# The cross query projection as three rounded 32-bit passes instead of one single-precision product

**Trace summary.** One profiled execution on the slowest core, in us unless ns is written; L12 is line 12 of the kernel. 1 busy time (PEld: TensorE's weight loads), 2 busy tenths in 40 slices (PEclk: granted clock), 3 DMA queues, 4 the chain that ended last, 5 costly groups with the idle time before them and its releaser, 6 DMA issues.

```text
span 240.2 us, 6856 instructions
## 1 busy us (share of the span) xinstructions
PE 229.3 (95%) x2242; PEld 203.9 (85%) x2242; DVE 191.3 (80%) x945; ACT 164.7 (69%) x546; POOL 92.3 (38%) x151
## 2 busy tenths in 40 slices
PE   6996999999999999999999999999899999999991
PEld 6895897987887878978868868798899999999991
DVE  2795589987889889898988877897999755766885
ACT  3766759998989897989999999597447333332000
POOL 4345966828716392245635760302310000100111
PEclk9999999999999999999999999999999999999998
DMA  6999100000000000000000000000000000000000
GB/s 195 368 343 410 45 4 0 3 1 4 0 4 3 0 4 1 3 0 4 1 3 1 3 0 5 0 3 0 4 0 0 3 1 3 1 25 0 22 25 23
DMA packets 6723, 9.10 MB, mean 38 GB/s; under 512 B 1056, under 2 KB 5280, under 8 KB 6304
## 3 DMA queue, kind: packets, MB, share of 16 engines
q1 hardware_dynamic: 4176, 7.09, 8.2%
q10 hardware_dynamic: 2512, 1.57, 2.3%
HBM read 8.14 MB, written 0.52 MB: 36 GB/s over the span
## 4 chain that ended last, share of the span: by engine, by line
PE 83%; DVE 3%; SPq 3%; DMA 3%; issue 3%; POOL 3%; ACT 0%; POOLq 0%; DVEq 0%; ACTq 0%
PE bank L1417 12%; PE bank L1903 11%; PE bank L1329 9%; PE bank L1330 8%; PE bank L1331 8%; PE bank L1426 6%; PE bank L1402 6%; PE bank L1467 6%; PE bank L1435 3%; PE bank L1411 3%; DMA router_sb<-in_routerT 3%; PE bank L1442 1%; POOL probs_s L289 1%; PE bank L1359 1%; PE bank L1357 1%
## 5 line engine op out<-in xcount | busy, mean ns | idle before, releaser
L487 ACT ACTIVATE probs_s<-masked_s,nmax_s 128x128 f32<-128x128 f32 x128 | 49.8, 394 | 1.7 <-PE bank L1417 1.7
L289 POOL TENSOR_TENSOR probs_s<-probs_s,rec_sum_s 128x512 f32<-128x512 f32 x32 | 33.7, 1055 | 42.4 <-DVE rec_sum_s L788 42.4
L490 ACT ACTIVATE probs_c<-masked_c,nmax_c 128x128 f32<-128x128 f32 x128 | 40.6, 394 | 1.1 <-DVE nmax_c L781 1.1
L548 ACT ACTIVATE silu<-bank 128x256 f32<-128x256 f32 x54 | 20.0, 384 | 30.0 <-PE bank L1331 27.8
L1329 PE MATMUL bank<-ctx_hi,gu_hi 128*128 128x256 f32 x128 | 38.3, 300 | 0.0
L1330 PE MATMUL bank<-ctx_lo,gu_hi 128*128 128x256 f32 x128 | 35.7, 279 | 0.0
L1331 PE MATMUL bank<-ctx_hi,gu_lo 128*128 128x256 f32 x128 | 35.7, 279 | 0.0
L781 DVE CUSTOM_DVE_ANT_0 masked_c<-bank,mask_add 128x128 f32<-128x128 f32 x128 | 29.0, 286 | 2.3 <-PE bank L1411 1.2
L781 DVE CUSTOM_DVE_ANT_0 masked_s<-bank,causal 128x128 f32<-128x128 f32 x128 | 28.9, 285 | 2.1 <-PE bank L1402 1.6
L466 POOL TENSOR_TENSOR mv<-mv,minus_half 128x1 f32<-128x1 f32 x8 | 4.4, 548 | 58.3 <-DVE mv L1298 58.1
L1329 PEld LDWEIGHTS bank<-ctx_hi,gu_hi 128*128 128x128 f32 x128 | 24.4, 190 | 0.8 <-ACT oc_sb L539 0.8
(11 more groups left out here) (159 smaller groups left out, 573.9 us busy)
## 6 DMA issues: line engine op xcount, KB each, us to landing
raw<-in_gateT SPq DMA_DIRECT2D x1, 1024.0 KB, 9.4
raw<-in_upT SPq DMA_DIRECT2D x1, 1024.0 KB, 11.7
down_sb<-in_down SPq DMA_DIRECT2D x1, 1024.0 KB, 14.4
raw<-in_wvT SPq DMA_DIRECT2D x1, 512.0 KB, 6.2
ctxT_all<-in_ctxT SPq DMA_DIRECT2D x1, 512.0 KB, 7.5
masked_c<-in_mask ACTq DMA_DIRECT2D x1, 512.0 KB, 7.9
x_tok<-in_x ACTq DMA_DIRECT2D x1, 512.0 KB, 18.4
wo_sb<-in_woT SPq DMA_DIRECT2D x1, 512.0 KB, 8.3
```

The source lines that it names most:

```text
L289: pool.tensor_tensor(probs_s[:, g % 2], probs_s[:, g % 2], spread(rec_sum_s[:, 4 * g:4 * g + 4], 2, S), ALU.mult).then_inc(normed[g], 1)
L487: last = act.activation(probs_s[:, g % 2, i, :], masked_s[:, g % 2, i, :], ACT.Exp, scale=-1.0, bias=nmax_s[:, h:h + 1], accum_out=rsum_s[ ...
L490: last = act.activation(probs_c[:, g % 2, i, :], masked_c[:, g % 2, i, :], ACT.Exp, scale=-1.0, bias=nmax_c[:, h:h + 1])
L548: act.activation(silu[:, i % NS, :], g, ACT.Silu).then_inc(silued, 1)
```

**Timings so far.**

- median of three runs: 241.64 us
- profiled execution: 241.99 us
- its span: 240.2 us
- TensorE matmul busy: 229.3 us (95%)
- VectorE busy: 191.3 us (80%)
- ScalarE busy: 164.7 us (69%)
- GpSimd busy: 92.3 us (38%)
- share of TensorE in the chain that ended last: 83%
- mean granted TensorE clock, as a share of full speed: 0.996

**Task.**

```python
def _L0_xattn_ref(q, k, v, mask, Wq, bq, ...):      # H = 16 heads of DK = 8
    qh = _split_heads(q @ Wq.T + bq, B, S)
    kh = _split_heads(k @ Wk.T + bk, B, S)
    vh = _split_heads(v @ Wv.T + bv, B, S)
    scores = jnp.einsum('bhqd,bhkd->bhqk', qh, kh) / np.sqrt(DK)
    scores = jnp.where(mask[:, None, :, :] == 0, NEG, scores)
    attn = jax.nn.softmax(scores, axis=-1)
...
x = _layernorm(x + _L0_attn_ref(x, ...), axis=-1)
x = _layernorm(x + _L0_xattn_ref(x, ctx_1024, ctx_1024, ...), axis=-1)
x = _layernorm(x + _L0_ffn_ref(x, ...), axis=-1)
```

**Change tried.** The query weights are split once into a rounded high part and the remainder (`cwq_hi`, `cwq_lo`), on GpSimd, after the four `normalise` steps of the first sequence. For each sequence VectorE writes x1T in two steps: a rounded copy, and the difference of the bank and that copy. The projection becomes three passes of 128 columns: high by high, high by low, low by high.

```diff
+        cwq_hi = sb("cwq_hi", [P, D], F32R)
+        cwq_lo = sb("cwq_lo", [P, D], F32R)
...
-        x1T = sb("x1T", [P, S])
+        x1T = sb("x1T", [P, 2, S], F32R)
...
+            def split_cwq():
+                pool.wait_ge(cwq_ready, 1)
+                pool.tensor_copy(cwq_hi[:], cwq_nat[:]).then_inc(cwq_ready, 1)
+                pool.wait_ge(cwq_ready, 2)
+                pool.tensor_tensor(cwq_lo[:], cwq_nat[:], cwq_hi[:].bitcast(F32), ALU.subtract).then_inc(cwq_ready, 1)
...
             normalise(3, 0)
+            split_cwq()
             own_k(0)
...
             def evac_x1T(n, b):
                 dve.wait_ge(x1T_ps, n + 1)
                 wait(dve, cq_proj, n)
-                dve.tensor_copy(x1T[:], b[:, 0:S]).then_inc(x1T_evac, 1)
+                dve.tensor_copy(x1T[:, 0], b[:, 0:S]).then_inc(x1T_high, 1)
+                dve.wait_ge(x1T_high, n + 1)
+                dve.tensor_tensor(x1T[:, 1], b[:, 0:S], x1T[:, 0].bitcast(F32), ALU.subtract).then_inc(x1T_evac, 1)
...
             def project_qc(n, b):
                 pe.wait_ge(x1T_evac, n + 1)
                 if n == 0:
-                    pe.wait_ge(cwq_ready, 1)
-                pe.matmul(b[:, 0:S], cwq_nat[:], x1T[:], start=True, stop=True).then_inc(cq_proj, 1)
+                    pe.wait_ge(cwq_ready, 3)
+                split_product(b[:, 0:S], (cwq_hi[:], cwq_lo[:]), (x1T[:, 0], x1T[:, 1])).then_inc(cq_proj, 1)
```

More of the change, by code:

```diff
@@ L209, in build_decoder @@
         (wo_s, res1_done, stat1_done, aggr1_done, var1_done, pow1_done, x1_ready, x1bo_done,
-         x1T_ps, x1T_evac, cq_proj, cq_evac) = [sem(n) for n in (
+         x1T_ps, x1T_high, x1T_evac, cq_proj, cq_evac) = [sem(n) for n in (
              "wo_s res1_done stat1_done aggr1_done var1_done pow1_done x1_ready x1bo_done "
-             "x1T_ps x1T_evac cq_proj cq_evac").split()]
+             "x1T_ps x1T_high x1T_evac cq_proj cq_evac").split()]
         (oc_evac, oct_ps, rec_c, ccat_done, ccatT_ps, ccatT_evac, wo_c, res2_done, stat2_done, aggr2_done, var2_done, pow2_done,
```

**Effect.** Run time went up by 0.85%.

The kernel took 243.52 us (median of four runs, 243.23 to 243.9) against 241.5 us for the kernel before on the same chip: a ratio of 1.0085, with a 95% interval of 1.007 to 1.01. That is 2.0 us slower (1.7 to 2.4).

A forecast was written before the change was run, and what follows sets the result against it. TensorE was taken to bound the kernel where the change acts. Passes 0.9 plus waits 0.9 us, less about 0.3 swallowed by other waits: 241.6 + 1.5 = 243.1 us, range 241.7 to 245.2.

The forecast's parts named there:

- The price of a pass: TensorE projection: three rounded 128-column passes take 0.33 us against 0.22, +0.11 for each of eight sequences, +0.9 us in all.
- The wait for the low part: Projection waits for x1T, about 0.3 us later: nearly all of it in each of the last two sequences, 0.9 us in all.
- The added work on VectorE: Eight subtraction steps, 2.6 us of work on VectorE, busy 80% of the span: fits into idle time, adds nothing.
- Other waits that swallow some: Over the whole kernel, other waits swallow about 0.3 us of the 1.8 us summed loss.
- Weights split on GpSimd: Splitting the query weights once on GpSimd should be hidden.
- one of three cases: TensorE projection: 128-column rounded pass at 0.11 us if weight load or something fixed sets it; other cases 0.06 and 0.22.

**Why the prediction was right in its direction and size, and where a step of it failed.**

The main cause of the 2.0 us is the added VectorE step, the subtraction that makes the low part of x1. Put into the kernel before by itself, with the projection still one single-precision product, it costs 1.55 us (ratio 1.0064, 1.0051 to 1.0077). The three passes by themselves, without the subtraction, cost 0.75 us (ratio 1.0031, 1.0019 to 1.0044). Together that is 2.3 us against the 2.0 measured for the whole change (1.7 to 2.4), so within the intervals the two add up. The subtraction costs in two ways: TensorE waits for the low part at the projection, and VectorE reaches its later steps later.

- **The price of a pass.** The prediction bounded a rounded pass of 128 columns by 0.06, 0.11 and 0.22 us, took the middle with no row of such a pass behind the choice, and so counted 0.9 us for three passes in place of the two instructions of the single-precision product in eight sequences. The middle held. The weight loads of the changed kernel's sixth projection show it (timeline of TensorE's weight loads: start us, us, engine, line):

```profile
123.03 0.19 PEld L1340 LDWEIGHTS bank<-x1T,cwq_hi 128*128 128x128 f32 x1 [0.57 <-issue]
123.14 0.19 PEld L1341 LDWEIGHTS bank<-x1T,cwq_hi 128*128 128x128 f32 x1
123.25 0.19 PEld L1342 LDWEIGHTS bank<-x1T,cwq_lo 128*128 128x128 f32 x1
123.36 0.30 PEld L1462 LDWEIGHTS bank<-cwo_sb,ccatT 128*128 128x128 f32 x2
```

  Loads start 0.11 us apart, and so do the passes (123.20 and 123.31). The Trainium skill, "TensorE: Matmul & The Clock Gate", section "LDWEIGHTS (loading the stationary operand)", gives a load about as many nanoseconds as it has columns, divided by 1.2; for 128 columns that is an estimate of 107 ns. The 0.11 us between the load starts agrees with it, though the record of one load lasts 0.19 us. In the fifth sequence a 512-column pass ran just ahead, and the first load started 0.15 us ahead of its pass (104.99 and 105.14); there the second pass started 0.06 us after the first (105.20), and the third again followed 0.11 later. So the 0.11 goes with the loads and not with the passes themselves. The term was a little large, 0.9 for a measured 0.75 (0.46 to 1.06): in the last sequence a longer product costs nothing, since VectorE is busy with other steps (the last of them from 151.98 to 152.40 us before the change) until it takes the bias.
- **The wait for the low part.** The prediction gave the last two sequences the whole added step of about 0.3 us, and the other six 0.3 together. The step starts 0.30 to 0.33 us after the copy, and in the last two the projection does start 0.33 us later against it. But two others pay almost all of it as well, the third (0.26) and the sixth (0.33). The four together are 1.25 us in place of 0.9. When the two passes on the high part were put first, so that TensorE waited only ahead of the third, 0.7 us came back with the same VectorE work, by the timelines (the starts of each step in the profile laid over those of the kernel before) all of it in the third, sixth and seventh sequence, which shows that this wait is a cause there. The last sequence won back 0.01: its cross scores wait for a bias that VectorE adds 0.32 us later in any case. So of the two sequences that the prediction counted in full, the amount in the last one held by luck: it stays without the wait.
- **The added work on VectorE: the step that failed.** The prediction let the eight added steps fit into VectorE's idle time, "and add nothing", on the ground that the engine is busy only 80% of the span. Where it matters it has no idle time: in the fifth sequence VectorE runs from the copy of x1T to the bias of the projection without a gap (104.39 to 106.39 us before the change), so the added step moved the bias by some 0.3 us and the cross scores by 0.2, although TensorE did not wait at the projection. With the subtraction alone this cost 0.35 us over all sequences, behind the start of the projection. With the passes on the high part first, the timelines lose 1.30 us, against 0.61 with the three passes and no subtraction; so 0.69 us of the subtraction stay when the wait at the projection is gone, 0.29 of them in the last sequence. Some of the 0.69 is still a wait ahead of the third pass, and no run takes the subtraction off VectorE, so its split is read from the timelines and not shown by a run of its own. An average share of busy time could not show this cost.
- **Other waits that swallow some.** The prediction took off 0.3 us for overlaps. The two parts measured apart exceed the whole by 0.3 us, but their intervals are as wide as that, so it is not shown; by the timelines they exceed it by 0.13 (0.61 and 1.61 against 2.09). The forecast of 1.5 us came out 0.5 us short: the wait and VectorE's work were each about 0.35 us too small, and the passes 0.15 too large.
- **Weights split on GpSimd.** It was expected to be hidden, and it is: its two steps take 0.28 and 0.46 us once, at 25.43 and 25.80 us, ten microseconds ahead of the first projection at 35.77, and the kernel that has this split, no subtraction and a single rounded pass is 0.6 us faster than the kernel before.

**What to carry to other kernels.**

A product of 128 columns is priced by its weight loads: three rounded passes load weights three times where one single-precision product loads them twice, so at 128 columns the split bought no time, and its operands still have to be made. A step added between two engines costs its whole latency wherever the consumer started right as the producer ended; look at that gap in every repetition, not in two, and then at what stands behind the step in the producer's own list. In the last sequence here the added step cost 0.29 us with the wait and 0.28 without it, through VectorE's own list. If the split must stay, issue the passes that need only the high part first: here that won back 0.7 of the 2.0 us.

**What the traces show of the hardware.**

The prediction had a rounded pass of 128 columns that costs hardly less than one of 256 as one of three cases; the traces settle on it. A rounded pass costs 0.23 us at 512 columns, 0.12 at 256 and still 0.11 at 128, by the chain of waits of the changed kernel (start us, us, what):

```profile
104.84 0.23 PE bank L1369
...
110.89 0.12 PE bank L1341
```

and the load starts above. Going from 256 to 128 columns saves 0.01 us, and per pass the rounded format was then no cheaper than one of the two instructions of the single-precision product (0.11 each). The first two of the three passes multiply by the same weights, one right behind the other, and still the trace records a load for each in all eight sequences.
